# Two tiles of phi(K)^T V behind the K projection of every even tile, in place of one behind each

### What does this kernel compute?

```python
xn = layernorm(x)                                  # x: 16 x 2048 x 1024
k = split_heads(xn @ Wk.T + bk)                    # 16 x 16 heads x 2048 x 64
v = split_heads(xn @ Wv.T + bv)
k = where(k > 0, k + 1, exp(k))                    # phi
kv = einsum('bhnd,bhnm->bhdm', k, v)               # sum over the tokens
k_sum = k.sum(axis=2)
out = einsum('bhnd,bhdm->bhnm', phi(q), kv) / max(phi(q) . k_sum, 1e-6)
y = x + out @ Wo.T + bo + ffn(xn)
```

### Which lines change?

Blocks of phi(K)^T V are called only behind K of tiles with an even number, for the two tiles before it; tile 4 keeps its block of four. The last two tiles go into the first query group together. Waits, buffers and the products themselves stay as they are.

```diff
             proj(t, 0, s_wk, range(8)).then_inc(t_k, 1)
-            for r in (range(NF) if t == NF else [t - 1]):
-                kv(r)
+
+            if t % 2 == 0:
+                for r in range(NF) if t == NF else (t - 2, t - 1):
+                    kv(r)
             if t + 1 < TD:
...
             q_pair(g, 0)
             if g == 0:
+                kv(NT - 2)
                 kv(NT - 1)
             q_pair(g, 1)
```

### What did one profiled run look like?

How to read it: one execution, slowest core, us unless ns; L and a number is a source line. 1 busy time by engine, 2 the same in 40 slices (tenths; PEclk the granted TensorE clock), 3 DMA queues, 4 the chain that set the end, 5 groups by cost and what they waited for, 6 DMA issues and landing times.

```text
span 953.0 us, 12965 instructions; the slowest of 8 cores (949.8 to 953.0 us)
## 1 busy us (share of the span) xinstructions
PE 929.5 (98%) x4733; PEld 427.9 (45%) x4828; DVE 415.0 (44%) x617; ACT 318.8 (33%) x440; POOL 31.3 (3%) x57
## 2 busy tenths in 40 slices
PE   5999999999999999999999999999999999999998
PEld 3444444444444444444444444444444444444443
DVE  4546657655466127315611731471156117314611
ACT  2343333444374017204510730373055006304500
POOL 3010000000010000000000000100000000000000
PEclk8999999999999999999999999999999999999999
DMA  9956777799482230032013002800310130022011
GB/s 177 205 107 138 142 141 143 144 174 164 100 134 44 68 109 1 1 111 67 1 45 111 22 2 89 176 1 17 105 56 1 59 105 15 1 101 77 1 45 67
DMA packets 51342, 77.77 MB, mean 82 GB/s; under 512 B 30288, under 2 KB 30416, under 8 KB 51280
## 3 DMA queue, kind: packets, MB, share of 16 engines
q1 hardware_dynamic: 42160, 58.02, 21.4%
q0 software_dynamic: 8976, 18.88, 13.2%
q10 hardware_dynamic: 144, 0.03, 0.0%
HBM read 72.20 MB, written 16.78 MB: 93 GB/s over the span
## 4 chain that ended last, share of the span: by engine, by line
PE 96%; DMA 2%; issue 1%; DVE 1%; ACT 1%; POOL 0%; DVEq 0%; ACTq 0%; POOLq 0%
PE p L932 23%; PE p L719 23%; PE p L900 22%; PE p L872 12%; PE p L921 11%; PE p L891 1%; PE p L737 1%; DMA s_kvw<-wkt 1%; PE p L751 1%; DMA s_wq<-x 1%; PE p L910 0%; ACT s_xnt L365 0%; ACT s_wo L379 0%; PE p L711 0%; DVE s_msk L625 0%
## 5 line engine op out<-in xcount | busy, mean ns | idle before, releaser
L719 PE MATMUL p<-s_kvw,s_xnt 128*128 128x512 bf16 x993 | 228.3, 381 | 8.2 <-DMA s_kvw<-wkt 4.6
L900 PE MATMUL p<-s_xnt,s_win 128*128 128x512 bf16 x1006 | 224.8, 379 | 2.3 <-DVE s_msk L625 1.4
L932 PE MATMUL p<-s_kvw,s_msk 128*128 128x512 bf16 x1017 | 225.9, 379 | 0.4
L654 DVE TENSOR_TENSOR s_x<-p,s_x 128x1024 f32<-128x1024 f32 x31 | 38.0, 1225 | 281.6 <-PE p L932 281.6
L900 PEld LDWEIGHTS p<-s_xnt,s_win 128*128 128x128 bf16 x1024 | 100.1, 98 | 122.5 <-issue 2.2
L932 PEld LDWEIGHTS p<-s_kvw,s_msk 128*128 128x128 bf16 x1024 | 100.2, 98 | 120.8
L719 PEld LDWEIGHTS p<-s_kvw,s_xnt 128*128 128x128 bf16 x1024 | 98.1, 98 | 123.0 <-issue 10.0
L431 ACT ACTIVATE s_phi<-p,s_bcol 128x512 bf16<-128x512 f32 x64 | 43.7, 683 | 320.9 <-PE p L872 320.9
L921 PE MATMUL p<-s_wo,s_phi 128*128 128x512 bf16 x490 | 114.1, 379 | 1.2
L872 PE MATMUL p<-s_xnt,s_wq 128*128 128x512 bf16 x496 | 113.6, 379 | 0.8
L921 PEld LDWEIGHTS p<-s_wo,s_phi 128*128 128x128 bf16 x512 | 50.1, 98 | 60.4
(11 more groups left out here) (85 smaller groups left out, 430.3 us busy)
## 6 DMA issues: line engine op xcount, KB each, us to landing
s_x<-x SPq DMA_DIRECT2D x60, 512.0 KB, 3.9
y<-s_x SPq DMA_DIRECT2D x31, 512.0 KB, 2.6
s_wo<-wot POOLq DMA_DIRECT2D x16, 256.0 KB, 5.7
s_win<-wint POOLq DMA_DIRECT2D x8, 512.0 KB, 6.9
s_kvw<-woutt POOLq DMA_DIRECT2D x1, 4096.0 KB, 29.8
s_wq<-x SPq DMA_DIRECT2D x4, 512.0 KB, 7.2
s_kvw<-wkt POOLq DMA_DIRECT2D x8, 256.0 KB, 11.2
s_kvw<-wvt POOLq DMA_DIRECT2D x8, 256.0 KB, 21.5
```

The lines of the kernel that those rows point to most:

```text
L654: V.tensor_tensor(s_x[buf_x(s)], pp[slot], s_x[buf_x(s)], ALU.add).then_inc(v_y, 1)
L719: i = T.matmul(pp[slot][:, 512 * half:512 * (half + 1)], s_xnt[g][:, 512 * c + 128 * q:512 * c + 128 * (q + 1)], s_w[:, 1024 * c + 512 * h ...
L900: i = T.matmul(pp[slot][:, 512 * ab:512 * (ab + 1)], s_win[:, 2048 * c + c0:2048 * c + c0 + 128], s_xnt[g][:, 512 * c:512 * (c + 1)], star ...
L932: i = T.matmul(pp[slot][:, 512 * half:512 * (half + 1)], s_msk[:, 512 * n + 128 * i_:512 * n + 128 * (i_ + 1)], s_wout[:, 1024 * n + 512 * ...
```

### How fast was the old version?

| what | value |
|---|---|
| time, median of 3 | 955.83 us (955.67 to 956.94) |
| the profiled execution | 954.04 us, span 953.0 us on its slowest core |
| TensorE products busy | 929.5 us, 98% of the span |
| VectorE / ScalarE busy | 415.0 us / 318.8 us |
| share of TensorE in the chain of waits | 96% |
| line 737 (phi(K)^T V) in that chain | 1% |
| line 719 (K and V projections) in that chain | 23% |
| granted TensorE clock, all cores | 0.996 to 1.0 |

### What was predicted before the run?

TensorE was taken to set the pace in the projection stage, at 7.38 us a tile. Saving 0.10 + 0.11 = 0.21 us on each of 14 visits gave 2.9 us less: 952.9 us, range 951.5 to 954.8.

### What happened to the run time?

Change in run time: -0.3%.

| what | before | after |
|---|---|---|
| median of all 17 runs each | 956.78 us | 954.68 us |
| ratio after / before | - | 0.997, 95% interval 0.9957 to 0.9982 |
| span of the slowest core in the profiled execution | 953.0 us | 954.3 us |
| span of the fastest core in the profiled execution | 949.8 us | 947.5 us |

The ratio leaves out the few runs in which cores of the chip ran at a lower clock. By the ratio the kernel became faster by 0.3% (0.18% to 0.43%), which is 2.9 us (1.7 to 4.1) of 955.83; the two medians of the table lie 2.1 us apart.

The account below looks back on a forecast made before the run.

Parts of the forecast that it names:

- The sum: TensorE, projection stage: 0.21 us a visit, times 14 visits fewer, is 2.9 us or 0.3% saved.
- 0.21 us a visit: Cost of a phi(K)^T V visit beyond its products: 0.10 us per merged tile plus 0.11 us for entering the block.
- Nothing new should wait: Projection stage: phi(K) of an even tile has some 2.7 us in hand for its buffer; V projection finds its slot free.
- a pair frees its phi(K) and V buffers too late for the next tile: Strongest way to a slower kernel: 13 even tiles each wait 0.5 us, giving 959 us; slower had chance 0.06.
- I expect all of it at the end: The whole 2.9 us leaving the TensorE queue in the projection stage should also leave the kernel's time.

### Why was the prediction right?

**The main cause.** The gain is the price of 14 entries into and exits from phi(K)^T V on TensorE. The 29 separate visits became 15 with the same products, and a core on which no input comes late then needs 209.2 us in place of 212.2 us from the first to the last of these products, 3.0 us less. Cutting each of the 27 single blocks into two visits, again with the same products, lengthened the same stage to 218.3 us on all cores, 0.226 us a visit, and the kernel by 0.46%: the number of visits moves the time. With 8 products on weights that fill all 128 columns of the array, in place of 16 on 64 columns, the visit showed no price beyond its products (7.36 us from block to block, of which 6.90 are the projections and 0.46 the products, where 8 full-width transposes take 0.45). That the half width is the reason is likely and not shown alone, since these products also grew from 65 to 128 columns.

**The sum held.** The prediction took 0.21 us a visit, from the block of four tiles beside the single block and from the projection products around a block beside those of the output stage. The runs gave 0.226 us by doubling the visits, and 3.1 / 14 = 0.22 us where both kernels loaded only a quarter of Wq and W_in. Times 14, it forecast 2.9 us and 952.9 us; the measured ratio of 0.997 gives 2.9 us (1.7 to 4.1) on the time before of 955.83. That these two agree to the tenth is luck, as the width of the interval says; the 3.0 us of the stage do not depend on it. The absolute time was 954.68 us, 1.8 us above the forecast and close to the upper end of its range, while the kernel before, measured beside it, took 956.78 in place of 955.83.

**What the price is made of** the prediction did not say. In the trace the first weights of a block, which fill half of the array, are loaded only as the last projection product leaves: the load path stands idle for 0.42 us, though in the kernel with full-width blocks the first load of a block starts 0.21 us ahead of its product. With full-width weights the idle time is gone. The Trainium skill, "TensorE: Matmul & The Clock Gate", section "The mechanism", lets a load run beside products in flight only where it goes to other rows of the array or to a second set of weights; full-width loads on the same rows do overlap here (loads of 98 ns between products 216 ns apart, without a gap), so by that rule they go to the second set. The Trainium skill, on the same page, section "Back-to-back issue gap", gives N / 2.4 + 2.5 ns as the gap of a single product, an estimate of 215.8 ns at 512 columns, and about 131 ns for a stream of loads and products; the trace, which is such a stream, agrees with the first and not with the second (32 products in 6.90 us, 215.6 ns each).

**"Nothing new should wait" looked at too few inputs.** The prediction feared that a pair frees its phi(K) and V buffers too late for the next tile. That cost nothing: no wait on this hand-over stands in any trace. But it did not ask for the transposed input of the K projection, which lands by DMA beside the loads of Wq and W_in. In two traces of the changed kernel the K projection waits 11.3 and 9.5 us for it, summed over eight cores, against 1.1 and 2.3 us before. With three quarters of Wq and W_in not loaded (the lighter loads below), no core of either kernel waits, so the loads cause these waits (one trace of each, on eight cores).

**"I expect all of it at the end" came out right, for a reason that the prediction did not have.** The time is that of the slowest of eight cores, and one late tile, a K projection that waits for its transposed input, on one core is enough to set it: in the second trace of before the slowest core, 954.8 us, is the one that waited 2.1 us. So in that execution the kernel before paid for a late tile too. The lighter loads made it 0.23% faster (0.11% to 0.35%), and the changed kernel, from 0.997 to 0.9945 of before, 0.25%. With the lighter loads the change is worth 0.9945 / 0.9977 = 0.9968, with the full ones 0.997. The spans of all eight cores, which every run lists, say it more sharply. Averaged over the cores and over the runs that enter the ratios, the change gives 3.0 us with full loads (952.9 to 949.9, 14 runs each, from two series) and 3.2 us with the lighter ones (952.0 to 948.8, 9 and 5 runs), each with a standard error of about 0.25 us. The lighter loads take 0.9 us off the kernel before and 1.1 us off the changed one. So the loads cost both kernels nearly the same, and on the average core the extra waits took some 0.2 us of the gain, with a standard error of 0.35; on the slowest core (2.8 us with full loads, 3.6 with lighter ones) up to about 2 us are not excluded.

**Whether the change brings more waits at all is open.** The two traces of each kernel say so, the averages over the runs hardly do, and the kernel with full-width weights, which keeps one block behind each tile at 7.36 us from block to block, waited 7.6 us in its one trace. If the change does bring them, the following is a possible way, argued and not shown. VectorE starts a tile's chain at the end of a K projection. Before, these ends are 7.38 us apart; now they are 6.90 and 7.64 us apart by turns, since only every second tile carries a block. The transposes' issues on SyncE, of core 3 of before and then of after, show it:

```profile
101.29 1.22 SPq L285 DMA_TRANSPOSE s_xnt<-s_xn  x1
...
108.67 1.22 SPq L285 DMA_TRANSPOSE s_xnt<-s_xn  x1
...
116.06 1.23 SPq L285 DMA_TRANSPOSE s_xnt<-s_xn  x1
```
```profile
101.85 1.22 SPq L285 DMA_TRANSPOSE s_xnt<-s_xn  x1
...
109.49 1.22 SPq L285 DMA_TRANSPOSE s_xnt<-s_xn  x1
...
116.39 1.22 SPq L285 DMA_TRANSPOSE s_xnt<-s_xn  x1
```

An even tile's transpose comes after the short gap, and every wait over 1 us in the two traces of the changed kernel stands ahead of an even tile's K. A chunk of W_in is issued when the transpose before it has landed and takes 6.6 us in the median, so after the shorter gap it covers more of the next transpose. No run of the paired kernel spaced the transposes evenly again, so the faster pace alone could also do it, and the evenly paced kernel with full-width weights shows that waits of up to 3.4 us need no uneven pace.

### What carries over to other kernels?

Count how often TensorE leaves its long products for a block of small ones on half-width weights: here each such visit cost 0.22 us beyond its products, with 8, 16 or 32 of them, so grouping the small products pays by the visit, and a longer group already in the trace gives the price beforehand. When a grouping shortens the distance to a DMA landing or makes it uneven, look at the slack of every input of that stage, in its busiest stretch of transfers, and not only at the buffers that the change names. Where the metric is the slowest of eight cores, one profiled execution of each kernel can point the wrong way, as 953.0 against 954.3 us did here; compare cores without late inputs stage by stage, and the average over cores and runs, before a difference between single traces is called an effect of the change.

### What did the runs show of the hardware that was not expected?

A wait can cost more than its length. On core 3 of the first trace of after, granted clock by stretch (window; length; busy time of PE, PEld, DVE, ACT, POOL with counts; PEclk; DMA share; GB/s):

```profile
229.00:246.00 17.00, 14.87 (x96) 6.63 (x96) 9.32 (x13) 5.94 (x10) 1.06 (x2) 1.00 0.96 152
246.50:248.00 1.50, 1.47 (x6) 0.66 (x7) 0.00 (x0) 0.00 (x0) 0.00 (x0) 0.87 1.05 275
248.00:249.00 1.00, 1.00 (x4) 0.41 (x3) 0.00 (x0) 0.00 (x0) 0.00 (x0) 0.50 0.88 141
249.00:250.00 1.00, 1.00 (x4) 0.33 (x3) 0.00 (x0) 0.00 (x0) 0.00 (x0) 0.50 0.90 324
250.00:251.80 1.80, 1.80 (x8) 0.53 (x8) 0.00 (x0) 0.00 (x0) 0.00 (x0) 0.72 0.15 59
```

The wait of 2.27 us without products ends at 246.53. Behind it the granted clock fell to 0.50, the lower of its two levels (1.2 of 2.4 GHz), and the next 16 products took 5.23 us in place of 3.54: 1.7 us on top of the wait. With the 3.3 us of waits that makes 5.0 of the 5.4 us by which this core's stage exceeds 209.2 us. Waits of 3.36 and 2.35 us in the kernel with full-array blocks (cores 5 and 7) did the same:

```profile
235.14 5.30 PE L718 MATMUL p<-s_kvw,s_xnt 128*128 128x512 bf16 x16 [3.36 <-DMA s_xnt<-s_xn]
...
242.27 5.30 PE L718 MATMUL p<-s_kvw,s_xnt 128*128 128x512 bf16 x16 [2.35 <-DMA s_xnt<-s_xn]
```

But waits of 2.31 us (core 0 of the second trace of after) and 2.10 us (core 5 of the second trace of before) did not: the 16 products behind them have their usual 3.61 us, at a granted clock of 1.00. So in these runs the length of a wait near 2.3 us does not by itself decide it.
